# A Mamba-2 layer with a sparse gated FFN on one core: GpSimd's faded state and weighed x ahead of the variance's root, the skip product on ScalarE, a sum of squares by three halving adds on VectorE

## The chip, the cores and the metric

The program runs on one core of one Trainium2 chip. The metric is the device time of one execution in microseconds (us). Engine names in the profile: PE is TensorE, PEld its weight loads, DVE is VectorE, ACT is ScalarE, POOL is GpSimd, SP issues DMAs.

## The reference, cut to what matters

Sequence length 2048, width 512, inner width 1024, 16 heads of 64, state 128. The kernel cuts the sequence into 16 chunks of 128 tokens; the reference's chunk of 64 gives the same sums.

```python
zxbcdt = u @ in_proj_w.T                       # z, x, B, C, dt
xBC = silu(conv(xBC))                          # 4 taps
states = einsum(B, decay_states, x * dt)       # one state for each chunk
state = state * chunk_decay + states           # carried from chunk to chunk
y = Y_diag + Y_off + x * D_skip                # the skip product is x * D_skip
y = y * silu(z)                                # the gate
y = y * rsqrt(mean(y * y) + eps) * norm_w      # the sum of squares over 1024 channels
x1 = x + ga * (y @ out_proj_w.T)
h = layernorm(x1) * (1 + cb) + sb              # the variance's root
out = x1 + gb * ffn_2to4_sparse(h)
```

## The kernel before, in words

Three stages follow each other with a barrier between them: `project_stage` (products of the input and the convolution), `scan_stage` (the 16 chunks), `ffn_stage`. Every product in full precision is made of three matmuls with rounded high and low parts (`three_pass`, L79 to L81). The change touches `scan_stage` alone.

In `scan_stage` the order of the work is written out by hand: each engine has a `body(c, r, prev, prev2, nxt)` that runs once for each chunk c, and an engine executes its own body strictly from top to bottom. Semaphores order the engines against each other: `wait_ge(sem, n)` holds the engine, and with it everything behind it in its body. `over_chunks` writes out bodies 0, 1, 14 and 15 and loops over the others. r is the parity of the chunk and picks one of two buffers. A body works on several chunks at once; seen from body d:

- **PE**: `off` for chunk d (L1291, the state times C; it waits for `x_kept` of d), `turn_x1` of d-2 (L1283, turns the normalised row; it waits for `x1_centred`), decay segments of d+1 (L1247) and their mask (L1238), the new states of d (L1305; they wait for `off_scaled` and `left_weighed`), the out-projection of d-1 (L79 to L81; 18 matmuls, then the product that sums over partitions (L1274), `turn_x` of d+1 (L1255, waits for `state_made`), then 6 more matmuls), and last the y sums of d (L1324, L1328), whose halves raise `y_summed`.
- **DVE**: `yoff` of d (L1060), `low_y` of d-1 (L1105), mask and decays of d+1 (L1046, L1054), between them `sum_squares` of d-1 (L1109), the state of d+1 (L1074), the mean square (L1116), `split_g` of d-2 (L1129), `finish` (L1138) and `deviation` (L1122 to L1125) of d-1, and at the end `gate_y` of d: twice an add (L1091) and a product (L1099), then it raises `gated`.
- **ACT**: `high_y` of d-1 (L1196; waits for `gated`), decays of d+1 (L1158), `modulate_g` of d-2 (L1183), `square_y` of d-1 (L1201), decays again, `high_g` (L1190), `keep_x` of d+1 (L1164; copies the turned x out of PSUM and raises `x_kept`), `keep_b` (L1176), and `centre` of d-1 (L1171; waits for the root that POOL makes).
- **POOL**: `pick_columns` (L971), `invert_rms` of d-1 (L990), `invert` of d-1 (L976 to L985; the variance's root and the offset, four small instructions), `fade` of d+1 (L1005; the state times the chunk's decay), `weigh_left` of d+1 (L998; x times its decay, waits for `x_kept`), and, behind a wait for `gated` of d, `skip_part` of d+1 (L966; x times D_skip into the one buffer `dx`, which `gate_y` of d reads and overwrites).
- **SP**: `load_xbc` of d+2 waits for `off_ready` and `dx_made` of d; `load_z` of d+2 waits for `gated`.

So `skip_part` of chunk d+1 can't start before the gate of chunk d has ended, whichever engine makes it, because both use `dx`.

Of the kernel before, what the change touches and what calls it, by code (L numbers as in the profile page):

```python
# [20 lines left out]
ALU = mybir.AluOpType  # L21
ACT = mybir.ActivationFunctionType
AX = mybir.AxisListType

P = 128
# [7 lines left out]
CT = DI // P  # L33
# [787 lines left out]
def scan_stage(nc, sem, sb0, ps, x, xz_dram, x1_dram, gT_dram, ident, upto, ones, neghalf, eps,  # L821
               modcol, dt, mx, gT_h, gT_l, raw, w_gu):
    with ExitStack() as st:
        def sb(name, shape, dt=F32):
            return sb0(name, shape, dt, st)
# [3 lines left out]
        xz = sb("xz", [P, 2, NST, P])  # L829
# [8 lines left out]
        dx = sb("dx", [P, CT, P])  # L838
# [3 lines left out]
        ysq = sb("ysq", [P, CT, P])  # L842
        ysum = sb("ysum", [P, P])
# [24 lines left out]
        with nc.Block() as block:  # L868
# [9 lines left out]
            def turn(c, r):  # L878

                return c // 2 if isinstance(c, int) else (c - r) // 2  # L880
# [9 lines left out]
            def chunk_cols(ap, c):  # L890

                if isinstance(c, int):
                    return ap[:, c, :]
                return ap[:, bass.ds(c, 1), :].rearrange("p o h -> p (o h)")

            def by_head(ap, width):
                return ap.unsqueeze(2).broadcast_to([P, NH, width])

            def over_chunks(eng, body):

                body(0, 0, False, False, True)
                body(1, 1, True, False, True)
                with eng.Fori(0, NCH // 2 - 2) as i:
                    body(i * 2 + 2, 0, True, True, True)
                    body(i * 2 + 3, 1, True, True, True)
                body(NCH - 2, 0, True, True, True)
                body(NCH - 1, 1, True, True, False)
# [52 lines left out]
            @block.gpsimd  # L960
            def _(pool):

                def skip_part(c, r):

                    pool.wait_ge(sem(f"xbc_loaded{r}"), turn(c, r) * 16 + 16)
                    pool.tensor_tensor(dx[:, :, :], xz[:, r, 0:CT, :], mx.dskip[:, :].unsqueeze(2).broadcast_to([P, CT, P]),  # L966
                                       ALU.mult).then_inc(sem("dx_made"), 1)

                def pick_columns(c, r):

                    pool.tensor_copy(segw[:, r, :], chunk_cols(mx.seg_cols, c)).then_inc(sem("seg_picked"), 1)  # L971

                def invert(c, r):

                    pool.wait_ge(sem("x1_step"), c * 2 + 2)
                    pool.tensor_tensor(rstd[:, r:r + 1], mv[:, r, 1:2], eps[:, 0:1], ALU.add)\  # L976
                        .then_inc(sem("x1_rstd"), 1)
                    pool.wait_ge(sem("x1_rstd"), c * 4 + 1)
                    pool.tensor_tensor(offset[:, r:r + 1], zero[:, :], mv[:, r, 0:1], ALU.subtract)\
                        .then_inc(sem("x1_rstd"), 1)  # L980
                    pool.wait_ge(sem("x1_rstd"), c * 4 + 2)
                    pool.tensor_tensor(rstd[:, r:r + 1], rstd[:, r:r + 1], neghalf[:, 0:1], ALU.pow)\
                        .then_inc(sem("x1_rstd"), 1)
                    pool.wait_ge(sem("x1_rstd"), c * 4 + 3)
                    pool.tensor_tensor(offset[:, r:r + 1], offset[:, r:r + 1], rstd[:, r:r + 1], ALU.mult)\  # L985
                        .then_inc(sem("x1_rstd"), 1)

                def invert_rms(c):
                    pool.wait_ge(sem("rms_step"), c + 1)
                    pool.tensor_tensor(rms[:, :], rms[:, :], neghalf[:, 0:1], ALU.pow)\  # L990
                        .then_inc(sem("rms_inverted"), 1)

                def weigh_left(c, r):

                    pool.wait_ge(sem("x_kept"), c + 1)
                    if not (isinstance(c, int) and c == 0):
                        pool.wait_ge(sem("states_ready"), c)
                    pool.tensor_tensor(xdl[:, :].rearrange("p (h d) -> p h d", h=NH),  # L998
                                       xtok[:, r, :].rearrange("p (h d) -> p h d", h=NH),
                                       by_head(chunk_cols(mx.left, c), HD), ALU.mult).then_inc(sem("left_weighed"), 1)  # L1000

                def fade(c):

                    pool.wait_ge(sem("state_made"), c + 1)
                    pool.tensor_tensor(faded[:, :].rearrange("p (h d) -> p h d", h=NH),  # L1005
                                       state[:, :].rearrange("p (h d) -> p h d", h=NH),
                                       by_head(chunk_cols(mx.whole, c), HD), ALU.mult).then_inc(sem("state_faded"), 1)

                def body(c, r, prev, prev2, nxt):
                    further = nxt and not (isinstance(c, int) and c == NCH - 2)  # L1010
                    if further:
                        pool.wait_ge(sem("seg_read"), (c + 1) * 4)
                        pick_columns(c + 2, r)
                    if prev:
                        invert_rms(c - 1)
                    if prev:
                        invert(c - 1, 1 - r)
                    if nxt:
                        fade(c + 1)
                        weigh_left(c + 1, 1 - r)  # L1020
                    if isinstance(c, int) and c == NCH - 2:
                        for k in range(2):
                            pool.wait_ge(sem(f"g_stored{k}"), 32 + 32 * (NCH // 4))
                        for k in range(2):
                            load_g(pool, sem, 0, k, gT_dram, gT_h, gT_l)
                    if nxt:
                        pool.wait_ge(sem("gated"), c + 1)
                        skip_part(c + 1, 1 - r)

                pool.memset(zero[:, :], 0.0)  # L1030
                pick_columns(0, 0)
                pick_columns(1, 1)
                weigh_left(0, 0)
                skip_part(0, 0)
                fade(0)
                over_chunks(pool, body)
                invert_rms(NCH - 1)
                invert(NCH - 1, 1)

            @block.vector  # L1040
            def _(dve):
# [64 lines left out]

                def sum_squares(c):
                    dve.wait_ge(sem("y_squared"), c + 1)
                    dve.tensor_reduce(ysum[:, :], ysq[:, :, :].rearrange("p t l -> p l t"), AX.X, ALU.add)\  # L1109
                       .then_inc(sem("squares_summed"), 1)  # L1110

                def mean_square(c):
# [41 lines left out]
            def _(act):  # L1154
                def decay(c, r, groups):
                    for g in groups:
                        act.wait_ge(sem("seg_read"), c * 4 + g + 1)
                        act.activation(M[:, r, 4 * g:4 * g + 4, :].rearrange("p h l -> p (h l)"), seg_bank[g % 2],  # L1158
                                       ACT.Exp).then_inc(sem("seg_exp"), 1)

                def keep_x(c, r):

                    act.wait_ge(sem("x_turned"), c + 1)
                    act.activation(xtok[:, r, :], pair_flat, ACT.Copy).then_inc(sem("x_kept"), 1)  # L1164
# [9 lines left out]
                def keep_b(c):  # L1174
                    act.wait_ge(sem("b_turned"), c + 1)
                    act.activation(btok[:, :], bt_ps, ACT.Copy).then_inc(sem("b_kept"), 1)  # L1176
# [21 lines left out]
                def square_y(c):  # L1198
                    if not (isinstance(c, int) and c == 0):
                        act.wait_ge(sem("squares_summed"), c)  # L1200
                    act.activation(ysq[:, :, :], y[:, :, :], ACT.Square).then_inc(sem("y_squared"), 1)  # L1201

                def body(c, r, prev, prev2, nxt):
                    if prev:
                        high_y(c - 1)
                    if nxt:
                        decay(c + 1, 1 - r, (0, 1))
                    if prev2:
                        modulate_g(c - 2, r)
                    if prev:  # L1210
                        square_y(c - 1)
                    if nxt:
                        decay(c + 1, 1 - r, (2, 3))
                    if prev2:
                        high_g(c - 2, r)
                    if nxt:
                        keep_x(c + 1, 1 - r)
                        keep_b(c + 1)
                    if prev:
                        centre(c - 1, 1 - r)  # L1220

                decay(0, 0, range(4))
                keep_x(0, 0)
                keep_b(0)
                over_chunks(act, body)
                high_y(NCH - 1)
                square_y(NCH - 1)
# [436 lines left out]
```

## Time and profile before

| | |
|---|---|
| median of 3 runs | 1151.96 us (1151.42 to 1153.78) |
| the profiled execution | 1152.52 us, its span 1150.5 us |
| mean granted TensorE clock | 0.966 |
| project_stage | 0 to about 291 us |
| scan_stage | about 291 to 611 us |
| ffn_stage | about 611 us to the end |

Busy time over the whole span is 1048.1 us (91%) on PE, 797.8 us (69%) on DVE, 403.8 us (35%) on ACT and 200.0 us (17%) on POOL. These shares are means over three stages of different kinds; a change in `scan_stage` is read from the rows of that stage. In a row of the timeline the numbers ahead of the engine are the start and the time of the instruction (of a run of equal ones, from the first start to the last end), and what stands in brackets is the idle time of the engine ahead of it and what ended it.

### The profile page before, as it was taken

What the parts mean: (1) busy time and instruction counts of PE and PEld (TensorE: products, weight loads), DVE (VectorE), ACT (ScalarE), POOL (GpSimd) and SP (SyncE); (2) the same over time, 40 slices, a digit from 0 to 9 for tenths busy, and PEclk for the clock granted to TensorE, in tenths of its full rate; (3) what the DMA queues carried; (4) which work ended last, traced back from release to release, by engine and by line L of the source; (5) the groups of instructions that cost most, each with busy time, mean ns of one, the idle gap of its engine ahead of it and who ended that gap; (6) DMA issues with size and microseconds to landing.
All of it is one profiled execution on the core that took longest, in us unless ns stands there. A gap on an engine that the chain in (4) does not pass through costs nothing. (4 is left out here: it accounts for less than half of the span.)

```text
span 1150.5 us, 14799 instructions
## 1 busy us (share of the span) xinstructions
PE 1048.1 (91%) x4886; PEld 822.8 (72%) x4886; DVE 797.8 (69%) x1114; ACT 403.8 (35%) x681; POOL 200.0 (17%) x207
## 2 busy tenths in 40 slices
PE   5999999997688888888876899999999999999998
PEld 2767888875465666565655788888888888888886
DVE  4764948396488888889854566847576775847576
ACT  3442525245344443534333332313232232323221
POOL 1100000211346464645430000000000000000000
PEclk8999999999799999999987999999999999999999
DMA  5761333234334343334275020303135230302001
GB/s 186 228 205 43 106 96 109 64 101 128 123 101 133 100 132 107 131 117 132 91 229 210 19 74 0 109 0 109 35 110 184 70 112 0 109 0 91 0 1 74
DMA packets 74927, 114.25 MB, mean 99 GB/s; under 512 B 5201, under 2 KB 46161, under 8 KB 74897
## 3 DMA queue, kind: packets, MB, share of 16 engines
q1 hardware_dynamic: 65632, 87.66, 23.7%
q0 software_dynamic: 8544, 24.91, 6.8%
q10 hardware_dynamic: 720, 1.31, 0.4%
q8 instruction: 16, 0.26, 0.1%
q14 instruction: 15, 0.11, 0.0%
HBM read 78.20 MB, written 35.65 MB: 99 GB/s over the span
## 5 line engine op out<-in xcount | busy, mean ns | idle before, releaser
L79 PE MATMUL ps<-gT_h,gu_h 128*128 128x512 f32 x512 | 201.1, 393 | 10.3 <-DVE gu_l L1481 6.8
L80 PE MATMUL ps<-gT_l,gu_h 128*128 128x512 f32 x512 | 200.6, 392 | 0.0
L81 PE MATMUL ps<-gT_h,gu_l 128*128 128x512 f32 x512 | 200.4, 391 | 0.0
L1549 DVE TENSOR_TENSOR hid<-sg,ps 128x512 f32<-128x512 f32 x64 | 43.8, 686 | 144.1 <-PE ps L81 95.8
L79 PE MATMUL ps<-hT_h,win_h 128*128 128x512 f32 (+1 forms) x304 | 125.1, 411 | 7.0 <-ACT xraw L621 4.1
L80 PE MATMUL ps<-hT_l,win_h 128*128 128x512 f32 (+1 forms) x304 | 122.3, 402 | 0.0
L81 PE MATMUL ps<-hT_h,win_l 128*128 128x512 f32 (+1 forms) x304 | 121.1, 398 | 0.0
L79 PEld LDWEIGHTS ps<-gT_h,gu_h 128*128 128x128 f32 x512 | 97.0, 189 | 31.4 <-issue 7.1
L81 PEld LDWEIGHTS ps<-gT_h,gu_l 128*128 128x128 f32 x512 | 97.0, 189 | 20.3
L80 PEld LDWEIGHTS ps<-gT_l,gu_h 128*128 128x128 f32 x512 | 97.1, 190 | 20.1
L79 PE MATMUL ps<-dn_h,hs_h 128*128 128x512 f32 x256 | 100.0, 391 | 2.0 <-DVE hs_l L1531 2.0
L80 PE MATMUL ps<-dn_l,hs_h 128*128 128x512 f32 x256 | 99.6, 389 | 0.0
L81 PE MATMUL ps<-dn_h,hs_l 128*128 128x512 f32 x256 | 99.6, 389 | 0.0
L1467 ACT ACTIVATE hs_h<-hid 128x512 fp32r<-128x512 f32 x64 | 39.6, 630 | 169.1 <-DVE hid L1526 92.9
L1456 ACT ACTIVATE sg<-ps 128x512 f32<-128x512 f32 x64 | 38.0, 596 | 169.7 <-PE ps L81 169.6
L424 DVE SCALAR_TENSOR_TENSOR conv<-xraw,cw,conv 128x512 f32<-128x512 f32 x120 | 92.8, 773 | 4.2
L79 PEld LDWEIGHTS ps<-hT_h,win_h 128*128 128x128 f32 x304 | 58.7, 193 | 22.3 <-ACT xraw L621 5.0
L81 PEld LDWEIGHTS ps<-hT_h,win_l 128*128 128x128 f32 x304 | 58.2, 191 | 13.5
L80 PEld LDWEIGHTS ps<-hT_l,win_h 128*128 128x128 f32 x304 | 58.2, 191 | 13.0 <-issue 1.0
L1305 PE MATMUL ps<-xdl,btok 128*128 128x512 f32 x64 | 39.9, 756 | 29.0 <-POOL xdl L998 28.4
L1054 DVE SCALAR_TENSOR_TENSOR M<-M,cbm 128x512 f32<-128x512 f32 x64 | 59.1, 963 | 3.2 <-ACT M L1158 1.5
L79 PEld LDWEIGHTS ps<-dn_h,hs_h 128*128 128x128 f32 x256 | 48.0, 188 | 13.4 <-issue 2.0
(191 smaller groups left out, 1872.9 us busy)
## 6 DMA issues: line engine op xcount, KB each, us to landing
xz_scratch<-stage SPq DMA_DIRECT2D x72, 256.0 KB, 2.3
ffn_raw<-w_gu SPq DMA_DIRECT2D x32, 512.0 KB, 3.4
xz<-xz_scratch SPq DMA_DIRECT2D x16, 640.0 KB, 3.9
xz<-xz_scratch SPq DMA_DIRECT2D x16, 512.0 KB, 3.6
ffn_raw<-w_down SPq DMA_DIRECT2D x16, 512.0 KB, 4.3
win_raw<-w_in SPq DMA_DIRECT2D x8, 580.0 KB, 4.9
xblk<-x POOLq DMA_DIRECT2D x4, 1024.0 KB, 7.7
wm<-w_mod POOLq DMA_DIRECT2D x4, 1024.0 KB, 6.2
```

The source lines that it names most:

```text
L79: pe.matmul(out, lh, rh, start=(start and i == 0), stop=False)
L80: pe.matmul(out, lh, rl, start=False, stop=False)
L81: last = pe.matmul(out, ll, rh, start=False, stop=(stop and i == n - 1))
L424: dve.scalar_tensor_tensor(out=u, in0=xraw[:, t, k:k + TB], scalar=cw[:, t, k:k + 1], in1=u, op0=ALU.mult, op1=ALU.add).then_inc(sem("conv ...
L1054: dve.scalar_tensor_tensor(out=m, in0=m, scalar=HUGE, in1=cbm[:, :].unsqueeze(1).broadcast_to([P, 4, P]), op0=ALU.min, op1=ALU.mult).then_ ...
L1305: last = pe.matmul(pair[:, n, :], btok[:, :], xdl[:, n * 512:(n + 1) * 512], start=True, stop=True)
L1456: act.activation(sg[:, j % 2, :], gate_bank[j % 2], ACT.Silu).then_inc(sem("gate_silu"), 1)
L1467: act.activation(hs_h[:, j, :], hid[:, j, :], ACT.Copy).then_inc(sem("hs_high"), 1)
L1549: dve.tensor_tensor(hid[:, j, :], sg[:, j % 2, :], up_bank[j % 2], ALU.mult)\
```

## The change

Three edits, all in `scan_stage`:

- POOL: `skip_part` is gone, with its wait for `gated`. `invert` of d-1 now stands behind `fade` and `weigh_left` of d+1; it stood ahead of them.
- ACT: `skip_part` is new: eight activations (Copy with a per-partition scale) of 128x128, one for each tile of 128 channels. In the body it stands ahead of `keep_x` of the same chunk, and it waits for `xbc_loaded` and for `gated` of the chunk before.
- DVE: `sum_squares` was one reduction of 1024 elements to 128 with a strided view; it is now three adds of 512, 256 and 128 elements, each with two operands in SBUF, with a wait on the engine's own semaphore between them.

```diff
--- before.py
+++ after.py
@@ -960,12 +960,6 @@
             @block.gpsimd
             def _(pool):
 
-                def skip_part(c, r):
-
-                    pool.wait_ge(sem(f"xbc_loaded{r}"), turn(c, r) * 16 + 16)
-                    pool.tensor_tensor(dx[:, :, :], xz[:, r, 0:CT, :], mx.dskip[:, :].unsqueeze(2).broadcast_to([P, CT, P]),
-                                       ALU.mult).then_inc(sem("dx_made"), 1)
-
                 def pick_columns(c, r):
 
                     pool.tensor_copy(segw[:, r, :], chunk_cols(mx.seg_cols, c)).then_inc(sem("seg_picked"), 1)
@@ -1013,25 +1007,21 @@
                         pick_columns(c + 2, r)
                     if prev:
                         invert_rms(c - 1)
-                    if prev:
-                        invert(c - 1, 1 - r)
                     if nxt:
                         fade(c + 1)
                         weigh_left(c + 1, 1 - r)
+                    if prev:
+                        invert(c - 1, 1 - r)
                     if isinstance(c, int) and c == NCH - 2:
                         for k in range(2):
                             pool.wait_ge(sem(f"g_stored{k}"), 32 + 32 * (NCH // 4))
                         for k in range(2):
                             load_g(pool, sem, 0, k, gT_dram, gT_h, gT_l)
-                    if nxt:
-                        pool.wait_ge(sem("gated"), c + 1)
-                        skip_part(c + 1, 1 - r)
 
                 pool.memset(zero[:, :], 0.0)
                 pick_columns(0, 0)
                 pick_columns(1, 1)
                 weigh_left(0, 0)
-                skip_part(0, 0)
                 fade(0)
                 over_chunks(pool, body)
                 invert_rms(NCH - 1)
@@ -1106,7 +1096,11 @@
 
                 def sum_squares(c):
                     dve.wait_ge(sem("y_squared"), c + 1)
-                    dve.tensor_reduce(ysum[:, :], ysq[:, :, :].rearrange("p t l -> p l t"), AX.X, ALU.add)\
+                    for level, n in enumerate((CT // 2, CT // 4)):
+                        dve.tensor_tensor(ysq[:, 0:n, :], ysq[:, 0:n, :], ysq[:, n:2 * n, :], ALU.add)\
+                           .then_inc(sem("squares_step"), 1)
+                        dve.wait_ge(sem("squares_step"), c * 2 + level + 1)
+                    dve.tensor_tensor(ysum[:, :], ysq[:, 0, :], ysq[:, 1, :], ALU.add)\
                        .then_inc(sem("squares_summed"), 1)
 
                 def mean_square(c):
@@ -1157,6 +1151,15 @@
                         act.wait_ge(sem("seg_read"), c * 4 + g + 1)
                         act.activation(M[:, r, 4 * g:4 * g + 4, :].rearrange("p h l -> p (h l)"), seg_bank[g % 2],
                                        ACT.Exp).then_inc(sem("seg_exp"), 1)
+
+                def skip_part(c, r):
+
+                    act.wait_ge(sem(f"xbc_loaded{r}"), turn(c, r) * 16 + 16)
+                    if not (isinstance(c, int) and c == 0):
+                        act.wait_ge(sem("gated"), c)
+                    for t in range(CT):
+                        last = act.activation(dx[:, t, :], xz[:, r, t, :], ACT.Copy, scale=mx.dskip[:, t:t + 1])
+                    last.then_inc(sem("dx_made"), 1)
 
                 def keep_x(c, r):
 
@@ -1214,6 +1217,7 @@
                     if prev2:
                         high_g(c - 2, r)
                     if nxt:
+                        skip_part(c + 1, 1 - r)
                         keep_x(c + 1, 1 - r)
                         keep_b(c + 1)
                     if prev:
@@ -1222,6 +1226,7 @@
                 decay(0, 0, range(4))
                 keep_x(0, 0)
                 keep_b(0)
+                skip_part(0, 0)
                 over_chunks(act, body)
                 high_y(NCH - 1)
                 square_y(NCH - 1)
```

On ACT, a body in the middle of the loop (`y_h` is `high_y`, `M` a decay, `g` is `modulate_g`, `ysq` is `square_y`, `g_h` is `high_g`, `xtok` is `keep_x`, `btok` is `keep_b`, `xn_s` is `centre`), before:

```order
L1158 ACTIVATE M<-ps 128x512 [waits seg_read]
L1190 ACTIVATE g_h<-g 128x512 [waits g_stored1,g_made]
L1163 REGISTER_ALU
L1164 ACTIVATE xtok<-ps 128x1024 [waits x_turned]
L1176 ACTIVATE btok<-ps 128x128 [waits b_turned]
L1168 ISA
L1171 ACTIVATE xn_s<-x,offset,rstd_s 128x512 [waits x1_turned,x1_rstd]
```

The same place now (`dx` is the skip product):

```order
L1152 ACTIVATE M<-ps 128x512 [waits seg_read]
L1193 ACTIVATE g_h<-g 128x512 [waits g_stored1,g_made]
L1157 ISA
L1161 ACTIVATE dx<-xz,dskip 128x128 [waits gated,xbc_loaded0]
L1161 ACTIVATE dx<-xz,dskip 128x128 x7
L1166 REGISTER_ALU
L1167 ACTIVATE xtok<-ps 128x1024 [waits x_turned]
L1179 ACTIVATE btok<-ps 128x128 [waits b_turned]
L1171 ISA
L1174 ACTIVATE xn_s<-x,offset,rstd_s 128x512 [waits x1_turned,x1_rstd]
```

Eight instructions and a wait for `gated` have come between `g_h` and `xtok`.

On POOL, the same body before, from the second instruction of `invert` on (`rstd_s` and `offset` are `invert`, `faded` is `fade`, `xdl` is `weigh_left`):

```order
L979 TENSOR_TENSOR offset<-zero,mv_s 128x1 [waits x1_rstd]
L981 REGISTER_ALU
L982 TENSOR_TENSOR rstd_s<-rstd_s,neghalf 128x1 [waits x1_rstd]
L984 REGISTER_ALU
L985 TENSOR_TENSOR offset<-offset,rstd_s 128x1 [waits x1_rstd]
L1005 ISA [waits state_made]
L1005 TENSOR_TENSOR faded<-state,decays 128x1024
L998 ISA [waits states_ready,x_kept]
L998 TENSOR_TENSOR xdl<-xtok,left 128x1024
L965 ISA [waits gated]
L966 TENSOR_TENSOR dx<-xz,dskip 128x1024 [waits xbc_loaded1]
```

And now:

```order
L999 TENSOR_TENSOR faded<-state,decays 128x1024
L992 ISA [waits states_ready,x_kept]
L992 TENSOR_TENSOR xdl<-xtok,left 128x1024
L969 ISA
L970 TENSOR_TENSOR rstd_s<-mv_s,eps 128x1 [waits x1_step]
L972 ISA
L973 TENSOR_TENSOR offset<-zero,mv_s 128x1 [waits x1_rstd]
L975 REGISTER_ALU
L976 TENSOR_TENSOR rstd_s<-rstd_s,neghalf 128x1 [waits x1_rstd]
L978 REGISTER_ALU
L979 TENSOR_TENSOR offset<-offset,rstd_s 128x1 [waits x1_rstd]
```

The four instructions of the root now stand behind `xdl`, and so behind its wait for `x_kept`; `dx` is gone from this engine.

## Rows read from the trace of the kernel before

**Rows 1.** Busy in one chunk: PE, PEld, DVE, ACT, POOL; PEclk, DMA share, GB/s

```profile
482.00:501.00 19.00, 15.43 (x96) 11.28 (x94) 16.25 (x21) 7.98 (x14) 10.30 (x10) 1.00 0.35 117
```

**Rows 2.** Timeline of ACT, one chunk

```profile
482.38 1.06 ACT L1196 ACTIVATE y_h<-y 128x1024 fp32r<-128x1024 f32 x1 [1.67 <-DVE y L1099]
...
484.29 1.51 ACT L1183 ACTIVATE g<-ps,modcol 128x128 f32<-128x128 f32 x4
485.67 1.08 ACT L1201 ACTIVATE ysq<-y 128x1024 f32<-128x1024 f32 x1
...
493.53 1.02 ACT L1164 ACTIVATE xtok<-ps 128x1024 f32<-128x1024 f32 x1 [5.28 <-PE ps L1255]
```

**Rows 3.** Timeline of DVE, the same chunk

```profile
485.44 2.66 DVE L1054 SCALAR_TENSOR_TENSOR M<-M,cbm 128x512 f32<-128x512 f32 x2
488.03 1.98 DVE L1109 TENSOR_REDUCE ysum<-ysq 128x128 f32<-128x1024 f32 x1
...
491.14 1.21 DVE L1074 TENSOR_TENSOR state<-faded,ps 128x1024 f32<-128x1024 f32 x1
...
499.17 1.82 DVE L1099 TENSOR_TENSOR y<-dx,xz 128x512 f32<-128x512 f32 x1
```

**Rows 4.** Timeline of POOL, the end of that chunk and the next one's start

```profile
498.53 1.90 POOL L1005 TENSOR_TENSOR faded<-state,decays 128x1024 f32<-128x1024 f32 x1
500.39 2.35 POOL L998 TENSOR_TENSOR xdl<-xtok,left 128x1024 f32<-128x1024 f32 x1
502.70 2.87 POOL L966 TENSOR_TENSOR dx<-xz,dskip 128x1024 f32<-128x1024 f32 x1
```

**Rows 5.** Timeline of ACT, `y_h` of the last two chunks

```profile
575.34 1.06 ACT L1196 ACTIVATE y_h<-y 128x1024 fp32r<-128x1024 f32 x1 [1.59 <-DVE y L1099]
...
591.36 1.06 ACT L1196 ACTIVATE y_h<-y 128x1024 fp32r<-128x1024 f32 x1 [0.47 <-DVE y L1099]
```

**Rows 6.** ACT's small activations (ns min/median/max, first and last start, forms)

```profile
L1176 ACT ACTIVATE btok<-ps x16: 272/278/278, 298.9 to 569.5; 128x128 f32<-128x128 f32 x16
...
L1183 ACT ACTIVATE g<-ps,modcol x64: 438/467/482, 335.2 to 608.7; 128x128 f32<-128x128 f32 x64
```

**Rows 7.** POOL's weighed x, all 16

```profile
L998 POOL TENSOR_TENSOR xdl<-xtok,left x16: 1901/2346/2348, 299.1 to 574.7; 128x1024 f32<-128x1024 f32 x16
```

**Rows 8.** The last chunk's root on POOL and its centring on ACT, timeline

```profile
604.25 0.19 POOL L976 TENSOR_TENSOR rstd_s<-mv_s,eps 128x1 f32<-128x1 f32 x1 [2.12 <-DVE mv_s L1125]
...
605.63 0.81 ACT L1171 ACTIVATE xn_s<-x,offset,rstd_s 128x512 f32<-128x512 f32 x1 [10.22 <-POOL offset L985]
```

**Rows 9.** DVE adds and subtractions of 512 and of 128 elements, all instances

```profile
L1129 DVE TENSOR_TENSOR g_l<-g,g_h x16: 670/681/692, 343.7 to 609.8; 128x512 fp32r<-128x512 f32 x16
...
L1046 DVE TENSOR_TENSOR cbm<-ps,upto x16: 276/278/292, 296.3 to 559.6; 128x128 f32<-128x128 f32 x16
```

**Rows 10.** Timeline of PE, one chunk and the start of the next

```profile
480.97 0.60 PE L1283 MATMUL ps<-ident,xn_s 128*128 128x128 f32 x4
...
484.17 1.95 PE L1305 MATMUL ps<-xdl,btok 128*128 128x512 f32 x4 [1.91 <-POOL xdl L998]
...
486.43 0.39 PE L79 MATMUL ps<-wo_h,y_h 128*128 128x512 f32 x1
...
492.40 1.09 PE L1255 MATMUL ps<-ident,xz 128*128 128x128 f32 x8 [1.49 <-DVE state L1074]
...
502.89 3.61 PE L1305 MATMUL ps<-xdl,btok 128*128 128x512 f32 x4 [2.07 <-POOL xdl L998]
...
506.81 0.39 PE L79 MATMUL ps<-wo_h,y_h 128*128 128x512 f32 x1
...
511.14 1.08 PE L1255 MATMUL ps<-ident,xz 128*128 128x128 f32 x8
```

**Rows 11.** Two neighbouring stretches around that start (columns as in Rows 1)

```profile
499.50:502.90 3.40, 1.33 (x10) 1.08 (x9) 3.40 (x3) 1.89 (x3) 3.40 (x3) 0.99 0.45 136
502.90:506.30 3.40, 3.40 (x5) 1.47 (x5) 3.27 (x4) 2.48 (x6) 3.38 (x2) 0.51 0.26 104
```

## The prediction

> **What bounds the kernel now.** The change lives in the 16 chunks of the scan, so I read that stage chunk by chunk: first the busy table of one chunk, then the timeline of each engine through it, then what each engine waited for. In the busy table DVE has 16.25 us of 19.0 and nobody else is near, save PE with 15.43 [rows 1]; ACT has 7.98. The reader should see that the loop turns at DVE's pace. I take as the mark of a chunk the end of its gate, which is where ACT's `y_h` starts. From 482.38 to 575.34 there are five chunks, 18.6 us each; the last one takes 16.0 [rows 2, 5].
>
> Next, what makes DVE slow. Its product y takes 1.82 us beside POOL's `faded` [rows 3, 4], though 512 elements with two operands in SBUF take 0.68 us elsewhere [rows 9]; two products M take 2.66 us beside POOL's work, which would be 1.2 us alone: the reduction starts at 488.03, takes 1.9, and the state starts at 491.14 with two products between [rows 3]. So DVE and POOL hold each other up. That is what the change is after: 1.1 us at y, 1.4 us at M.
>
> Last, the slack on ACT. It waits 5.28 us ahead of `xtok` [rows 2], room for the skip product. But the order matters: `xtok` starts at 493.53, while the gate of that chunk ends at 501.0 (499.17 plus 1.82) [rows 3]. The skip product needs the end of that gate, and now stands ahead of `xtok`.
>
> **The change part by part.** I set the end of the gate of chunk d-1 to 0 and follow what has to happen until the gate of chunk d ends. Times in us.
>
> 1. ACT, eight activations with one per-partition scale. The nearest rows: four with scale and bias take 1.51, that is 0.35 from start to start with 0.12 of overlap [rows 2, 6]; a plain one is 0.278 [rows 6], with that overlap 0.16. One pointer lies between two and none, so 0.26 each, 2.2 with the last one's tail. Bounds 1.4 and 2.9. Before, nothing of ACT was on the path here. Now at 2.2.
> 2. ACT, `xtok`: 1.02 [rows 2]. It was 7.5 ahead of this mark, now it ends at 3.2. PE's `off` for chunk d stands behind it.
> 3. POOL, `xdl`: it waits for `xtok`. 1.90 when nothing disturbs it, 2.35 at most [rows 7]. DVE has nothing with two SBUF operands to do then, so 1.90: at 5.1.
> 4. POOL, the root of chunk d-2, which now stands behind `xdl`: from its first instruction to the centring on ACT 605.63 minus 604.25, 1.38 [rows 8]: at 6.5. It used to end before the mark.
> 5. ACT, the centring: 0.81 [rows 8]: at 7.3. Only now comes `y_h` of chunk d-1, which used to start at 0, and behind it all the rest of ACT's body.
> 6. ACT from the start of `y_h` to the end of `ysq`: 485.67 plus 1.08 minus 482.38, 4.4 [rows 2]: at 11.7. Until then DVE has done `low_y`, the mask and two products (about 1.2, 0.3 and 1.2, from 8.4 on, done at 11.1) and waits.
> 7. DVE, sum of squares and two products up to the state: 3.1 before (491.14 minus 488.03) [rows 3]. The three adds cost 0.68, about 0.43 (between the ends) and 0.28 [rows 9], with two handovers 1.5 instead of 2.0; bounds 1.4 and, if the adds were no better than the reduction, 2.0. So 2.6: the state starts at 14.3. **The gain of the adds is 0.5 per chunk.**
> 8. From the start of the state to the end of the gate: 8.0 plus the product at 0.7 instead of 1.82, because `faded` is by then long done: 8.7 [rows 3, 9]. **The gate ends at 23.0**, against 18.6.
>
> PE's own way through the same chunk, as a check: `turn_x1` starts at 7.4; 1.29 to the states (484.17 minus 480.97 minus the wait of 1.91), 2.26 to the first out-projection, 4.33 from there to `turn_x` (511.14 minus 506.81), 7.5 from there to the end of the gate (492.40 to 499.17, and 0.7) [rows 3, 10]: 22.8. Both chains are of one length, so what delays PE delays the chunk.
>
> 9. The clock. After 2.07 us of idle the PE ran a stretch at a granted clock of 0.51, its lower level of 1.2 GHz, where it had been at 0.99 [rows 11]; states to out-projection took 3.92 instead of 2.26, so 1.66 more [rows 10]. Now PE will be idle from the end of its y sums, which lies before the mark, to 3.2, and, once `off` is done, again until 7.4. I therefore charge 1.66 on PE's way in every chunk: 24.4. Bounds: nothing, if the clock holds; 1.29 more, if `turn_x1` and what follows are slow too. The Trainium skill (TensorE: Matmul & The Clock Gate, "HAM oscillation — how this bites in real kernels") says that idle stretches between bursts of matmuls bring the lower clock back each time. By that rule the case without a clock cost hardly happens; the trace agrees as far as rows 11 go.
>
> **The sum.** 24.4 against 18.6 is 5.8 per chunk. It holds for 14 chunks, 2 to 15. The first has no root to wait for: `xdl` at 5.1, then 2.26, 4.33, 7.5 and 1.66 give 20.9, so about 3 more. Together 14 times 5.8 plus 3, **84 us**. The profiled execution took 1152.5 us, so 1236.7; it lies 0.6 above the median, against which I give 1236.
>
> Costed at nothing: POOL's `dx` (2.87 [rows 4]) leaves an engine that will idle for half of each chunk. SP's load of x and B waits for `dx_made`, which comes at 2.2 after the gate instead of 4.6 (502.70 plus 2.87 minus 501.0), and for `off_ready`, which comes later; the data are needed only in the next body, most of a chunk later. If that cover went, `turn_x` would wait for the transfer. `faded` comes earlier and is off the path. The loads for the FFN that POOL issues in body 14 stand behind the root, 5 us later, but the rest of the scan grows by as much. The ends of the scan and the FFN are untouched.
>
> A rule against the adds: the Trainium skill (GPSIMD Engine Reference, "8. Key points") says that GpSimd contends with VectorE instructions that have two SBUF inputs. The reduction had one such input, the adds have two. By the rule POOL's small copy of columns (done about then) could hold an add; the sum would be 0.3 per chunk, 4 us, more.
>
> **The rivals.**
>
> - **The clock holds.** All as above, but 23.0 per chunk: 14 times 4.4 plus 2 is 64 us, 1216. For it: many chunks of before ran at 1.00 [rows 1]. Against: the idle stretches double. Chance 0.13.
> - **Everything dearer.** The activations cost 2.9, `xdl` 2.35, and the PE is slow from `turn_x1` on: 0.7, 0.45 and 1.29 more, 26.8 per chunk: about 118 us, 1270. Milder mixes lie between. Chance 0.2.
> - **Faster**: the wait for the gate doesn't delay the loop, and the stalls between DVE and POOL vanish. Gain 1.1 at y, 1.4 at M, 0.5 for the adds, 3.0 in each of 15 chunks: 45 us, 1107. It decides at one point: whether the gate of d-1 ends before ACT reaches `xtok` of d. The rows put that end 7.5 us behind the start of `xtok` [rows 2, 3], and ACT's rows start in the order of its program, so for this the chain of steps 1 to 5 would have to be hidden somewhere. Chance 0.03.
> - **It does not do what it says**: the three adds take as long as the reduction, so step 7 gives nothing; 0.5 per chunk, 1243. It lies within the forecast and changes no sign. A time within 0.2% would need losses and gains to cancel: 0.01.
>
> **How the numbers follow.** The forecast, between about 1222 and 1252, has 0.63. The range runs from 1208 (the clock holds and the activations cost 1.6 instead of 2.2, 8 us less) to 1262 (the milder half of the dearer case); about 0.15 lies outside. A measurement of this kernel can tell about 0.2%. Faster by more 0.03, within it 0.01, slower 0.96.
>
> **What would show it.** In the changed profile: a chunk of about 24 us; ACT's `xtok` right behind eight `dx`, and these started by the gate; PE waiting over 4 us for ACT's `xtok` ahead of `off`, and again for `xn_s` ahead of `turn_x1`; POOL's `xdl` started by `xtok`, near 1.90 us; y at 0.7 and M undisturbed; the adds 1.4 to 1.5 us together; a granted clock visibly below 0.97 in the scan. The prediction is wrong if `xtok` still starts ahead of the gate's end, or if the chunk stays under 20 us.

## The result, and the profile after

The changed kernel takes 1231.97 us (median; 1231.02 to 1232.09) against 1151.88 us for the kernel before on the same chip: ratio 1.0688, 95% interval 1.0671 to 1.0705. It is 80 us slower. The forecast was 1236 us, the range 1208 to 1262.

The busy table of the page of the changed kernel (busy us, share of the span, instructions):

```profile
PE 1074.7 (87%) x4886; PEld 829.7 (67%) x4886; DVE 749.5 (61%) x1146; ACT 438.5 (36%) x809; POOL 140.7 (11%) x191
```

DVE and POOL have lost 48 and 59 us of busy time, and the program is still longer: the loop no longer turns at an engine's pace but along a chain of waits. The longest waits of the scan stage say which (who waited for whom; us in total, times, longest):

```profile
POOL rms L984 <- DVE rms L1110: 137.4, 15, 11.7
ACT dx L1161 <- DVE y L1089: 128.3, 13, 10.0
POOL xdl L992 <- ACT xtok L1167: 105.1, 13, 8.2
DVE yoff L1050 <- PE ps L1296: 96.4, 13, 7.5
...
PE ps L1296 <- ACT xtok L1167: 71.3, 13, 5.6
```

The first row is POOL with nothing else to do, and not part of the chain. Read as a chain, the others say: ACT's skip product waits for the gate, POOL's `xdl` and PE's `off` wait for ACT's `xtok` behind it, DVE waits for `off`. One chunk on ACT, then on POOL, DVE and PE, each from the timeline of the changed kernel:

```profile
482.04 2.44 ACT L1161 ACTIVATE dx<-xz,dskip 128x128 f32<-128x128 f32 x8 [9.81 <-DVE y L1089]
484.39 1.00 ACT L1167 ACTIVATE xtok<-ps 128x1024 f32<-128x1024 f32 x1
...
488.82 0.81 ACT L1174 ACTIVATE xn_s<-x,offset,rstd_s 128x512 f32<-128x512 f32 x1 [3.27 <-POOL offset L979]
489.54 1.04 ACT L1199 ACTIVATE y_h<-y 128x1024 fp32r<-128x1024 f32 x1
491.13 1.08 ACT L1152 ACTIVATE M<-ps 128x512 f32<-128x512 f32 x2 [0.55 <-PE ps L1252]
...
493.47 1.09 ACT L1204 ACTIVATE ysq<-y 128x1024 f32<-128x1024 f32 x1
...
505.99 2.45 ACT L1161 ACTIVATE dx<-xz,dskip 128x128 f32<-128x128 f32 x8 [9.94 <-DVE y L1089]
```

```profile
485.57 1.90 POOL L992 TENSOR_TENSOR xdl<-xtok,left 128x1024 f32<-128x1024 f32 x1 [8.03 <-ACT xtok L1167]
487.43 0.19 POOL L970 TENSOR_TENSOR rstd_s<-mv_s,eps 128x1 f32<-128x1 f32 x1
```

```profile
481.25 0.69 DVE L1089 TENSOR_TENSOR y<-dx,xz 128x512 f32<-128x512 f32 x1
489.39 1.23 DVE L1050 TENSOR_TENSOR yoff<-ps,decays 128x1024 f32<-128x1024 f32 x1 [7.45 <-PE ps L1296]
...
492.18 1.29 DVE L1044 SCALAR_TENSOR_TENSOR M<-M,cbm 128x512 f32<-128x512 f32 x2
494.59 1.15 DVE L1100 TENSOR_TENSOR ysq<-ysq 128x512 f32<-128x512 f32 x2 [1.11 <-ACT ysq L1204]
495.77 0.29 DVE L1103 TENSOR_TENSOR ysum<-ysq 128x128 f32<-128x128 f32 x1
...
497.19 1.21 DVE L1064 TENSOR_TENSOR state<-faded,ps 128x1024 f32<-128x1024 f32 x1
...
505.21 0.69 DVE L1089 TENSOR_TENSOR y<-dx,xz 128x512 f32<-128x512 f32 x1
```

```profile
485.44 3.78 PE L1296 MATMUL ps<-state,xz 128*128 128x512 f32 x4 [5.42 <-ACT xtok L1167]
489.69 1.11 PE L1288 MATMUL ps<-ident,xn_s 128*128 128x128 f32 x4 [0.47 <-ACT xn_s L1174]
...
491.38 1.88 PE L1310 MATMUL ps<-xdl,btok 128*128 128x512 f32 x4
...
493.66 0.50 PE L79 MATMUL ps<-wo_h,y_h 128*128 128x512 f32 x1
```

The gate ends at 481.94 and next at 505.90. In between every step starts where the one before ends: `xtok` behind eight `dx` (in [rows 2] it lay ahead of the gate), `xdl` at once behind `xtok`, the root at once behind `xdl`, the centring 1.4 us later, `y_h` at its end, 7.6 us after the gate instead of 0.1. DVE does nothing from 481.94 to 489.39. The two stalls of [rows 3] are gone: y takes 0.69 us in all 32 instances, and the first two M take 1.29 us together instead of 2.66. `xdl` takes 1.90 in all 16, against 2.35 in [rows 7].

### The profile page after: what moved, and what is told of

The parts are those of the page before. It is cut to its first block and busy times, and to the rows that moved or that the text cites. A ratio compares the mean times of both kernels' runs of the same rounds, so it can differ in the third digit from the quotient of the medians.

```text
span 1230.5 us, 14961 instructions
## 1 busy us (share of the span) xinstructions
PE 1074.7 (87%) x4886; PEld 829.7 (67%) x4886; DVE 749.5 (61%) x1146; ACT 438.5 (36%) x809; POOL 140.7 (11%) x191
## 5 line engine op out<-in xcount | busy, mean ns | idle before, releaser
L1296 PE MATMUL ps<-state,xz 128*128 128x512 f32 x64 | 60.3, 1097 | 83.1 <-ACT xtok L1167 83.1
L1161 ACT ACTIVATE dx<-xz,dskip 128x128 f32<-128x128 f32 x128 | 39.1, 389 | 148.6 <-DVE y L1089 148.6
L1050 DVE TENSOR_TENSOR yoff<-ps,decays 128x1024 f32<-128x1024 f32 x16 | 19.6, 1225 | 114.8 <-PE ps L1296 114.8
L1296 PEld LDWEIGHTS ps<-state,xz 128*128 128x128 f32 x64 | 18.7, 323 | 103.7 <-ACT xtok L1167 87.1
```

Source lines behind the costliest of these rows:

```text
L1050: dve.tensor_tensor(yoff[:, :].rearrange("p (h d) -> p h d", h=NH), pair_flat.rearrange("p (h d) -> p h d", h=NH), by_head(chunk_cols(mx.g ...
L1161: last = act.activation(dx[:, t, :], xz[:, r, t, :], ACT.Copy, scale=mx.dskip[:, t:t + 1])
L1296: last = pe.matmul(pair[:, n, :], xz[:, r, CT + 1, :], state[:, n * 512:(n + 1) * 512], start=True, stop=True)
```

## The experiments

Every number below is a ratio to the kernel before on the same chip, with its 95% interval, or the median time in us. For comparison, the change has 1.0688.

**late_skip.** The skip product on ACT, but one body later in the program. In body c ACT now makes the product of chunk c. It still stands ahead of `keep_x` of c+1, but the gate that it waits for, that of chunk c-1, is the one for which `y_h` at the top of the same body has already waited.

```diff
+                    if prev:
+                        skip_part(c, r)
                     if nxt:
-                        skip_part(c + 1, 1 - r)
                         keep_x(c + 1, 1 - r)
```

> The changed kernel, but ACT makes the skip product of chunk c in its own body c, behind high_g and ahead of keep_x of c+1, so keep_x of the next chunk never waits for a gate. POOL's new order and the three adds stay. Theory (the loop is held by the skip product's place on ACT): keep_x comes back to its old place; from the gate's end y_h at 0, ysq done at 4.4, state started at 7.1, gate ended 8.7 later, 15.8 us per chunk instead of 23.9, about 1110 us (1100 to 1125), below both kernels. Rival (the root's place behind xdl on POOL, or the eight activations themselves, make the loss): stays over 1200.

Measured: 1111.22 us, ratio 0.9638 (0.9622 to 0.9655). The same instructions in another order on one engine are 121 us apart. ACT of this kernel, one chunk (the first row shows where the skip product now lies):

```profile
494.53 2.47 ACT L1161 ACTIVATE dx<-xz,dskip 128x128 f32<-128x128 f32 x8
498.22 1.03 ACT L1167 ACTIVATE xtok<-ps 128x1024 f32<-128x1024 f32 x1 [1.22 <-PE ps L1261]
...
504.56 1.06 ACT L1199 ACTIVATE y_h<-y 128x1024 fp32r<-128x1024 f32 x1 [0.47 <-DVE y L1089]
...
513.97 1.03 ACT L1167 ACTIVATE xtok<-ps 128x1024 f32<-128x1024 f32 x1 [1.23 <-PE ps L1261]
```

`xtok` waits for PE again and not for itself, and the wait ahead of it has shrunk from 5.28 us [rows 2] to 1.22: the skip product fills 2.47 us of it, and the rest went with the shorter chunk. From `xtok` to `xtok` 15.75 us; 15.8 was forecast.

**two_dx.** The skip product stays where the change put it, but `dx` has two buffers, so it waits for the gate before the last.

```diff
-        dx = sb("dx", [P, CT, P])
+        dx = sb("dx", [P, 2, CT, P])
...
-                        act.wait_ge(sem("gated"), c)
+                        act.wait_ge(sem("gated"), c - 1)
```

> The changed kernel with two dx buffers in turn; the skip product stands where the change put it, ahead of keep_x, but waits only for the gate before the last. Theory (the wait for the gate is what costs, not the 2.4 us of work or its place): ACT does the work in the 5 us in which it waits for the turned x; about 1110 us (1100 to 1125), as with the skip product behind. Rival (the 2.4 us of activations on ACT are the cost): over 1180.

Measured: 1110.94 us, 0.9641 (0.9624 to 0.9657), the same as late_skip. So neither the 2.4 us of work nor the place by itself costs anything: it is the wait for a gate that has not ended yet, in front of `keep_x`.

**root_back.** The changed kernel with POOL's old order.

```diff
+                    if prev:
+                        invert(c - 1, 1 - r)
                     if nxt:
                         fade(c + 1)
                         weigh_left(c + 1, 1 - r)
-                    if prev:
-                        invert(c - 1, 1 - r)
```

> The changed kernel with only POOL's order of before: the root ahead of faded state and weighed x. Theory: ACT's skip product still holds xtok until 3.4 us after the gate; PE's off then runs at the low clock for 3.8 us, so turn_x1 can start only 0.4 us earlier than now, and faded falls on the product y again (1.1 us): 23.5 to 24.5 us per chunk, 1225 to 1240 us. Rival (the root behind xdl is a link of its own, 3.3 us of the chain): ACT's y_h starts 3.3 us earlier and 14 chunks gain up to 46 us, 1186.

Measured: 1235.24 us, 1.0711 (1.069 to 1.0733): no gain. Its timelines, ACT, then PE, then DVE:

```profile
488.40 1.00 ACT L1167 ACTIVATE xtok<-ps 128x1024 f32<-128x1024 f32 x1
...
489.46 0.80 ACT L1174 ACTIVATE xn_s<-x,offset,rstd_s 128x512 f32<-128x512 f32 x1
490.17 1.04 ACT L1199 ACTIVATE y_h<-y 128x1024 fp32r<-128x1024 f32 x1
494.10 1.09 ACT L1152 ACTIVATE M<-ps 128x512 f32<-128x512 f32 x2 [2.88 <-PE ps L1252]
...
496.43 1.09 ACT L1204 ACTIVATE ysq<-y 128x1024 f32<-128x1024 f32 x1
```

```profile
489.45 3.78 PE L1296 MATMUL ps<-state,xz 128*128 128x512 f32 x4 [6.53 <-ACT xtok L1167]
493.03 0.79 PE L1288 MATMUL ps<-ident,xn_s 128*128 128x128 f32 x4
```

```profile
484.14 1.81 DVE L1089 TENSOR_TENSOR y<-dx,xz 128x512 f32<-128x512 f32 x1
```

The gate ends at 485.95. `y_h` now starts 4.2 us after it, 3.4 earlier than in the changed kernel. Yet `ysq` ends 11.6 after the gate instead of 12.6: between the two ACT waits 2.88 us for the decay segments (L1252), which PE reaches only after its slow `off` and `turn_x1`. So of the 3.4 us only 1.0 is left, and that is lost again at the end of the chunk, where `faded` is back on y (1.81 instead of 0.69). From gate to gate the chunk takes 24.0 us in both kernels. Two links run side by side, `xdl` and the root on POOL and `off` on PE, and taking away one leaves the other. A kernel without either was not run.

**skip_in_16.** The suspected cost made larger: 16 activations of half the size.

```diff
-                        last = act.activation(dx[:, t, :], xz[:, r, t, :], ACT.Copy, scale=mx.dskip[:, t:t + 1])
+                        for l in (slice(0, P // 2), slice(P // 2, P)):
+                            last = act.activation(dx[:, t, l], xz[:, r, t, l], ACT.Copy, scale=mx.dskip[:, t:t + 1])
```

> The changed kernel with the skip product cut into 16 activations of 128x64 instead of 8 of 128x128. In the changed kernel the 8 take 2.44 us, one every 0.293 us; a half is 0.053 us shorter, so 16 take about 3.9 us, 1.5 us more per chunk. Theory (the skip product lies wholly on the path from gate to gate): 1.5 us in each of 15 chunks, 22 us, 1254 us (1248 to 1260). Rival (PE's slow off and the states run beside it and hide part of it): 1232 to 1243.

Measured: 1250.8 us, 1.0848 (1.0829 to 1.0866). The skip product takes 3.93 us, 1.49 more; by the ratios that is 18 us over the changed kernel, and in the trace each of the 15 stretches from gate to gate is 1.3 longer. Most of it shows, a little less than was expected:

```profile
491.34 3.93 ACT L1162 ACTIVATE dx<-xz,dskip 128x64 f32<-128x64 f32 x16 [9.80 <-DVE y L1089]
```

**busy_pe.** PE kept busy in its two waits by small matmuls whose result nobody reads; they are additional work (`busy(n)` makes n of them, of 128x128), and the first group comes with a wait of its own for ACT's decays (`seg_exp`).

```diff
+                    if prev:
+                        pe.wait_ge(sem("seg_exp"), c * 4 + 4)
+                        busy(20)
                     pe.wait_ge(sem("x_kept"), c + 1)
...
                     last.then_inc(sem("off_ready"), 1)
+                    if prev2:
+                        busy(8)
```

> The changed kernel with work added that has no use: PE makes 20 small matmuls before it waits for x_kept and 8 more before it waits for the centred row, so that it is not idle there. Theory: the granted clock stays at its upper level through off and turn_x1, ACT's decays no longer wait 0.55 us for PE, and a chunk takes 23.3 instead of 23.9 us: 8 to 10 us less, 1223 us (1219 to 1227). Rival (the clock cost is the 1.66 us per chunk that the prediction charged, 23 us in all): 1207 to 1212. Another rival (the clock costs nothing here): 1230 to 1234.

Measured: 1224.87 us, 1.0619 (1.0602 to 1.0637); 7.1 us below the changed kernel by the medians, 8 by the ratios. The stretch of one chunk in this kernel, then stretches of the changed kernel (PE, PEld, DVE, ACT, POOL busy, granted clock, DMA):

```profile
481.00:504.50 23.50, 21.83 (x149) 17.54 (x149) 12.66 (x21) 10.24 (x23) 6.09 (x8) 1.00 0.28 95
```

```profile
485.40:489.40 4.00, 3.78 (x4) 1.17 (x4) 0.01 (x1) 0.73 (x2) 3.28 (x6) 0.50 0.00 0
489.60:490.90 1.30, 1.21 (x5) 1.20 (x6) 1.30 (x2) 0.98 (x2) 0.00 (x0) 0.54 0.62 79
490.90:493.60 2.70, 2.70 (x10) 1.36 (x8) 2.44 (x4) 2.47 (x7) 0.00 (x0) 1.00 0.52 205
```

With work in the gaps the clock stays at its upper level of 2.4 GHz through the whole chunk. Without it `off` runs at 1.2 GHz, 3.78 us instead of 1.98, and the clock is back 1.3 us after `turn_x1` starts. The added matmuls hold nothing up there: behind them PE still waits 0.76 us for `xtok` and 0.48 us for `xn_s`. What they give is not the same in every chunk. From the first gate to the second it is 2.2 us (20.7 instead of 22.9). In the 13 chunks behind it is 0.4 us on average (23.4 instead of 23.7): nothing in the first two of them, 0.5 in the later ones, where ACT's wait of 0.55 us for the decay segments is gone. The last chunk gains 0.5.

**adds_alone.** The kernel before with the three adds only (the diff is the change's own for `sum_squares`).

> The kernel before with only the three halving adds in place of the reduction. Theory: DVE sets the pace before, the adds save 0.5 us in each of 15 chunks: 1144 us (1140 to 1148). Rival (the adds, with two SBUF operands, are held by POOL, or the chunk is bound elsewhere): 1150 to 1156.

Measured: 1147.03 us, 0.9947 (0.9931 to 0.9964): 6.0 us, where 8 was worked out. The adds take 1.14 and 0.29 us, undisturbed. But behind the state DVE here waits 0.70 us for PE's product over partitions. It does so in five of the 13 chunks from the second gate on, 0.70 to 0.78 us (in the kernel before in six, 0.25 to 0.33), and these five take 18.5 to 18.7 us from gate to gate, as before; the other eight take 18.0 to 18.2. So in some chunks the gain is handed over to a wait:

```profile
486.51 1.14 DVE L1110 TENSOR_TENSOR ysq<-ysq 128x512 f32<-128x512 f32 x2
487.68 0.29 DVE L1113 TENSOR_TENSOR ysum<-ysq 128x128 f32<-128x128 f32 x1
...
491.01 0.16 DVE L1120 TENSOR_SCALAR rms<-ps 128x1 f32<-128x1 f32 x1 [0.70 <-PE ps L1278]
```

**root_behind_alone.** The kernel before with POOL's new order only: `invert` moved behind `weigh_left`, `skip_part` still last on POOL.

> The kernel before with only POOL's order changed: faded state and weighed x ahead of the root, the skip product still last on POOL and the reduction kept. Theory (in the kernel before the loop turned at DVE's pace and POOL's work on SBUF held DVE up): y is free of faded (1.1 us), M is free of dx (1.4 us), y_l pays 0.3 more; about 16.6 us per chunk, 1122 us (1114 to 1132). Rival (the root comes 0.7 us later and ACT, PE and DVE wait for it): 1150 to 1165.

Measured: 1126.01 us, 0.9764 (0.9748 to 0.978). DVE and POOL of this kernel:

```profile
493.71 0.18 DVE L1125 BATCH_NORM_AGGREGATE mv_s<-stats_s 128x2 f32<-128x6 f32 x1
...
496.28 0.69 DVE L1099 TENSOR_TENSOR y<-dx,xz 128x512 f32<-128x512 f32 x1
497.11 1.23 DVE L1060 TENSOR_TENSOR yoff<-ps,decays 128x1024 f32<-128x1024 f32 x1
498.25 1.91 DVE L1105 TENSOR_TENSOR y_l<-y,y_h 128x1024 fp32r<-128x1024 f32 x1
...
500.50 1.29 DVE L1054 SCALAR_TENSOR_TENSOR M<-M,cbm 128x512 f32<-128x512 f32 x2
```

```profile
490.66 1.90 POOL L1005 TENSOR_TENSOR faded<-state,decays 128x1024 f32<-128x1024 f32 x1
492.52 1.89 POOL L998 TENSOR_TENSOR xdl<-xtok,left 128x1024 f32<-128x1024 f32 x1
494.38 0.18 POOL L976 TENSOR_TENSOR rstd_s<-mv_s,eps 128x1 f32<-128x1 f32 x1
...
497.19 1.90 POOL L966 TENSOR_TENSOR dx<-xz,dskip 128x1024 f32<-128x1024 f32 x1 [1.45 <-DVE y L1099]
```

`faded` and `xdl` now run while DVE waits for PE, reads PSUM or takes the row's statistics, and the root still starts within 0.5 us of the statistics it needs. y and M are undisturbed (0.69, 1.29); only `y_l` is held by POOL's `dx` (1.91 instead of 1.22).

**late_skip_root_ahead, late_skip_reduction, skip_alone_late, root_behind_adds.** These four complete a table of the three edits, with the skip product at its better place. Each is a combination of the diffs above.

> The version with the skip product behind high_g on ACT, but with POOL's order of before (the root ahead). Theory: faded falls on y again (1.1 us) and xdl on y_l (0.4 us): 17.2 us per chunk, 1133 us (1126 to 1140), against 1111 with the new order. Rival (once the skip product has left POOL its order doesn't matter): 1109 to 1114.

> The version with the skip product behind high_g on ACT, but with the reduction in place of the three adds. Theory: a chunk there is held by DVE, so the 0.5 us per chunk show in full: 8 us over 1111, 1119 us (1116 to 1121). Rival (PE's way through that chunk is as long, so some of it hides): 1111 to 1115.

> The kernel before with the skip product on ACT behind high_g and nothing else changed: POOL's order and the reduction as before. Theory: M is free of POOL's dx (1.4 us per chunk), y and y_l are still held: 17.7 us per chunk, 1137 us (1132 to 1142). Rival (without the new order the move gives nothing): 1150 to 1154.

> The kernel before with POOL's new order and the three adds; the skip product stays on POOL. What is left to the version on ACT is the skip product's engine alone. Theory: 1126 less 5 to 8 us, 1119 us (1117 to 1122), so that the skip product's move to ACT is worth 8 us at its right place (it takes dx out of y_l's way, 0.75 us of the 1.9). Rival (the move is worth nothing): 1109 to 1113.

| | reduction | three adds |
|---|---|---|
| POOL's old order, skip on POOL | 1 (before) | 0.9947 (0.9931 to 0.9964) |
| POOL's old order, skip on ACT, late | 0.9876 (0.986 to 0.9893) | 0.9791 (0.9775 to 0.9807) |
| POOL's new order, skip on POOL | 0.9764 (0.9748 to 0.978) | 0.9706 (0.9686 to 0.9725) |
| POOL's new order, skip on ACT, late | 0.9692 (0.9676 to 0.9708) | 0.9638 (0.9622 to 0.9655) |

The medians are 1129.56, 1118.03, 1138.49 and 1118.92 us in the order of the names, each within its expectation. Every one of the three edits gains in every row and column: the adds 0.5 to 0.9%, the late skip product 0.7 to 1.6%, POOL's order 1.5 to 2.4%. The skip product is worth most where the old order leaves `dx` to fall on M, and least where `dx` only meets `y_l`. The best version is late_skip, 3.6% below the kernel before, with two_dx level with it.

## Why the prediction was right, point by point

**Steps 1 to 5, the chain from the gate to `y_h`.** Right in every link. In the chunk shown, `dx` took 2.44 us (2.2 was put), `xtok` ended at 3.45 (3.2), `xdl` at 5.53 (5.1), the centring started at 6.88 (6.5), `y_h` at 7.60 (7.3). late_skip and two_dx show that the first link makes the loss. That the root's place is a link was true of the trace, but root_back shows that it decides little alone: without it `ysq` ends 1.0 us earlier, not 3.4, since PE's slow `off` runs beside it. The prediction had the two chains as of one length and so allowed for this, but did not say it.

**Step 6, `y_h` to the end of `ysq`.** 4.4 was put, 5.02 measured; the difference is ACT's wait of 0.55 for PE.

**Step 7, the adds.** From their start to the start of the state 2.60 us, as forecast; the adds take 1.15 and 0.29, 0.5 less than the reduction. The fear that POOL's copy of columns holds an add did not come true: the copy ran at another time, ahead of the adds. In the kernel before only three quarters of the gain came through.

**Step 8, state to gate.** 505.90 minus 497.19 is 8.71; 8.7 was put.

**Step 9, the clock, is the term that was mis-sized.** The level was right (0.50 and 0.54), and the rule of the Trainium skill (TensorE: Matmul & The Clock Gate, "HAM oscillation — how this bites in real kernels") held in the stretches shown: the low level came back in the gap. The prediction charged 1.66 us on PE's way, for the stretch from the states to the first out-projection. That stretch took 2.28 us (491.38 to 493.66), as at the upper level (2.26), and busy_pe puts the whole cost of the clock at 0.4 us per chunk. The prediction assumed a second idle stretch ahead of `turn_x1`; but `off` at the low clock took 3.78 us and filled it (the wait was 0.47 us), and by `turn_x1` the clock was 1.3 us from its return. What it still costs comes in at step 6, where ACT waits 0.55 us for PE. Without the clock PE's way was put at 22.8 us; it is 23.4 in busy_pe. So inside the chunk 1.3 too much stand against 0.6 too little.

**The sum.** The marks come from the starts of ACT's skip product. From the second chunk's gate on:

```profile
340.50 2.45 ACT L1161 ACTIVATE dx<-xz,dskip 128x128 f32<-128x128 f32 x8 [10.66 <-DVE y L1089]
...
649.16 2.45 ACT L1161 ACTIVATE dx<-xz,dskip 128x128 f32<-128x128 f32 x8 [9.80 <-DVE y L1089]
```

That is 13 chunks of 23.7 us, where 24.4 was put and 18.6 was before: 5.1 more each, not 5.8. The last chunk adds 5.2, so 14 chunks give 72 us where 81 was put. The first was set too low: from 317.5 to 340.4 it took 22.9 us, about 5.6 more than before (17.3, between the ends of the first two gates), where 3 was put. The forecast let PE's new states follow `xdl` at 5.1 us after the gate and left out that `off` and the decay segments stand ahead of them in PE's program:

```profile
320.98 3.78 PE L1296 MATMUL ps<-state,xz 128*128 128x512 f32 x4 [5.42 <-ACT xtok L1167]
...
326.08 2.40 PE L1310 MATMUL ps<-xdl,btok 128*128 128x512 f32 x4
```

The states started at 8.6 us. The low clock has 2.2 us of this chunk, as busy_pe shows, 0.5 more than was charged. The remaining 2.5 us come ahead of the first gate (1.5) and behind the last (1.0); no run says why. 72, 5.6 and 2.5 make the 80 us. Two errors, 9 too much and 5 too little, cancel in part, and that is luck; the forecast was 4 us high. SP's loads were put at nothing, and rightly: no engine waits for a DMA in the scan of the changed kernel.

**The rival "faster".** It did not come true here, but what it says of the stalls was sound, and its time fits the kernel in which the wait holds nothing up: 1107 was worked out, and late_skip gives 1111. The point named as deciding, whether ACT reaches `xtok` behind the gate, is exactly what separates the two kernels.

## What to carry to other kernels

Where each engine runs a hand-written order, read a new wait by what stands behind it on the same engine, not by the work it guards: here 2.4 us of work with a wait ahead of a copy that used to run 7.5 us before the awaited event cost 5 us per chunk, and the same work a few lines elsewhere gained. Before giving up such an edit, try the other place or a second buffer. And judge an edit of several parts part by part: this one contains three that each gain alone, hidden under one misplaced line.

## What the runs showed of the hardware

- VectorE instructions with two operands in SBUF and GpSimd's instructions behave as if they excluded each other for whole instructions (a reading of the starts and ends; no run measured it by itself). y, 0.69 us alone, took 1.82 beside `faded`, and ended 0.55 us after it; `xdl` went from 1.90 to 2.35, and where `y_l` ran beside `dx` it took 1.91 instead of 1.22. VectorE's `yoff`, which reads PSUM, kept its 1.2 us beside `xdl` in the kernel before. ScalarE's skip product, which reads and writes SBUF, did not lengthen the two M beside it (1.28 us in late_skip).
- The eight activations of 128x128 with one per-partition scale took 0.388 us each and started 0.293 apart. The Trainium skill (ScalarE: Activation LUTs, "What ACT_TABLE_LOAD costs") gives 186 ns plus 0.833 ns per element, 93 more per pointer operand and as much of overlap; by it 0.386 and 0.293. The trace agrees, better than the forecast's mean of two neighbouring rows (0.26).
- On VectorE a reduction of 1024 elements to 128 through a strided view takes 1.98 us in the kernel before; the three halving adds take 1.44 in the changed one.
